# Value matmuls of the small-head attentions in two halves of the queries, and the pair of softmaxes added on GpSimd

**Profiler page.** How to read it: one execution, slowest core, us unless ns; L and a number is a source line. 1 busy time by engine, 2 the same in 40 slices (tenths; PEclk the granted TensorE clock), 3 DMA queues, 4 the chain that set the end, 5 groups by cost and what they waited for, 6 DMA issues and landing times. The chain is left out here.

```text
span 2261.9 us, 34088 instructions
## 1 busy us (share of the span) xinstructions
PE 2019.2 (89%) x10034; PEld 1326.5 (59%) x10034; DVE 1412.1 (62%) x2628; ACT 1161.4 (51%) x2103; POOL 368.1 (16%) x346
## 2 busy tenths in 40 slices
PE   5699988998799999999989985999999977987897
PEld 3344436776588888888567742444444423654775
DVE  4677734765655555554067778887887842725576
ACT  2266666776443333333454441666666665434543
POOL 3000004332211111110033341000000000001333
PEclk8699998999999999999989985999999998988998
DMA  3311001210000000000021204000000000000220
GB/s 131 105 30 30 22 8 60 84 56 19 13 7 8 7 7 7 7 5 3 8 92 70 70 10 126 16 16 15 15 15 15 15 1 1 1 1 21 90 77 37
DMA packets 44532, 74.75 MB, mean 33 GB/s; under 512 B 8256, under 2 KB 26360, under 8 KB 40840
## 3 DMA queue, kind: packets, MB, share of 16 engines
q1 hardware_dynamic: 44448, 73.70, 10.6%
HBM read 58.78 MB, written 13.92 MB: 32 GB/s over the span
## 5 line engine op out<-in xcount | busy, mean ns | idle before, releaser
L533 ACT ACTIVATE probs<-scoresT 128x512 f32<-128x512 f32 x768 | 429.5, 597 | 302.2 <-PE scoresT L634 296.0
L579 DVE TENSOR_REDUCE neg_max<-scores 128x1 f32<-128x512 f32 x768 | 488.7, 683 | 145.2 <-PE scores L628 143.1
L628 PE MATMUL scores<-k_stack,q_stack 96*128 96x512 f32 x768 | 344.7, 464 | 55.0 <-DMA k_stack<-scratch_k 55.0
L1038 PE MATMUL up_ps<-h_parts,w_up_parts 128*128 128x512 f32 x1200 | 320.7, 420 | 41.6 <-POOL w_down_parts L1236 31.8
L634 PE MATMUL scoresT<-q_stack,k_stack 128*128 128x512 f32 x768 | 330.1, 433 | 5.3 <-ACT probs L533 5.2
L1038 PEld LDWEIGHTS up_ps<-h_parts,w_up_parts 128*128 128x128 f32 x1200 | 240.7, 203 | 107.3 <-issue 40.4
L628 PEld LDWEIGHTS scores<-k_stack,q_stack 96*128 96x128 f32 x768 | 152.8, 199 | 240.9 <-DVE neg_max L579 163.0
L1174 DVE TENSOR_TENSOR hidden_parts<-hidden,hidden_parts 128x512 fp32r<-128x512 f32 x232 | 191.3, 846 | 79.1 <-ACT hidden_parts L1095 74.5
L634 PEld LDWEIGHTS scoresT<-q_stack,k_stack 128*128 128x128 f32 x768 | 144.6, 190 | 117.2 <-ACT probs L533 105.9
L1046 PE MATMUL down_ps<-hidden_parts,w_down_parts 128*128 128x512 f32 x792 | 207.6, 405 | 4.9 <-DVE hidden_parts L1174 4.4
L610 PE MATMUL values<-probs,v_group 128*32 128x512 f32 x1536 | 204.6, 604 | 8.2 <-ACT raw L539 4.3
(11 more groups left out here) (236 smaller groups left out, 2787.7 us busy)
## 6 DMA issues: line engine op xcount, KB each, us to landing
weights_of<-scratch_comb SPq DMA_DIRECT2D x25, 1024.0 KB, 4.7
scratch_q<-hi SPq DMA_DIRECT2D x16, 256.0 KB
scratch_k<-hi SPq DMA_DIRECT2D x16, 256.0 KB
q_stack<-scratch_q SPq DMA_DIRECT2D x16, 192.0 KB
k_stack<-scratch_k SPq DMA_DIRECT2D x16, 192.0 KB
q_stack<-scratch_q SPq DMA_DIRECT2D x32, 96.0 KB
k_stack<-scratch_k SPq DMA_DIRECT2D x32, 96.0 KB
w_up<-in_L_w SPq DMA_DIRECT2D x18, 128.0 KB
```

The lines of the kernel that those rows point to most:

```text
L533: nc.scalar.activation(probs[:, kt, j], st_ps[:, t % 2], ACT.Exp, scale=scale).then_inc(s["exp"].sem, 1)
L579: nc.vector.tensor_reduce(neg_max[:, gp % 2, t:t + 1], sc_ps[:, t % 4], X, ALU.max, negate=True).then_inc(s["max"].sem, 1)
L628: nc.tensor.matmul(sc_ps[:, t % 4], qs[r, gp, j, qt * P:(qt + 1) * P], ks[r, gp, j], start=True, stop=True).then_inc(s["scores"].sem, 1)
L1038: mm = nc.tensor.matmul(up_ps[:, n % 4], wup[:, q, w_part, k, t * P:(t + 1) * P], hp[:, h_part, cols(c)], start=w_part + h_part == 0, stop ...
```

**Timings so far.**

- median of 3 runs: 2263.38 us (2263.32 to 2264.3)
- the profiled execution's own time: 2263.63 us
- its span in the profile: 2261.9 us
- TensorE matmul busy: 2019.2 us (89%)
- VectorE busy: 1412.1 us (62%)
- ScalarE busy: 1161.4 us (51%)
- GpSimd busy: 368.1 us (16%)
- first to last exponential of layer 0 and 2: from 96.3 us, until 1851.5 us

**Computes.**

```python
# layer 0: 16 heads of 8 channels
p = softmax(q @ k.T * 8 ** -0.5)
out = p @ v

# layer 2: 32 heads of 4 channels, in pairs with shared values of 8 channels
attn1 = attend(q1, k1)        # softmax(q1 @ k1.T * 0.5) @ v12
attn2 = attend(q2, k2)
lam = exp(sum(lambda_q1 * lambda_k1)) - exp(sum(lambda_q2 * lambda_k2)) + LAMBDA_INIT
a = attn1 - lam * attn2
```

**Modification.** Three things change. A block of value matmuls becomes two of 256 queries each, issued after tiles 1 and 3 (the last block of the group before), 6 and 7, 9 and 11, 13 and 15, where whole blocks were issued after tiles 2, 6, 10 and 14. ScalarE copies `values` to `raw` before the exponential of tile 4, not after it. In layer 2 the values of the second softmax are multiplied by minus lambda when GpSimd gathers them (its column of ones stays), VectorE divides all four heads in one operation, and GpSimd adds the pair.

```diff
@@ -437,7 +437,7 @@
     K1 = 3 * hd
     KT = T // P
     TILES = 4 * KT
-    DIVIDE = 5 if differential else 2
+    DIVIDE = 2
     BODY = 4
     q_scr = g.scratch["q"].rearrange("(e r) t -> e r t", r=K1)
     k_scr = g.scratch["k"].rearrange("(e r) t -> e r t", r=K1)
@@ -451,7 +451,7 @@
          g.sb("max_parts", [TILES, 2, 2, P], F32) as max_parts, \
          g.sb("raw", [P, 2, T], F32) as raw, \
          g.sb("recip", [P, KT, 4], F32) as recip, \
-         g.sb("second", [P, 2, KT, 2, HD_V], F32) as pair_t, \
+         g.sb("second", [P, 2, KT, 4, HD_V], F32) as pair_t, \
          g.pb("scores", [P, 4, T], F32) as sc_ps, \
          g.pb("scoresT", [P, 2, T], F32) as st_ps, \
          g.pb("values", [P, T], F32) as o_ps, \
@@ -502,6 +502,7 @@
 
         @block.gpsimd
         def _(pool):
+            minus_lam = g.neg_lam[:].unsqueeze(2).unsqueeze(3).broadcast_to([P, KT, 4 // PAIR, HD_V])
             by_one = g.all_ones[:, 0:KT * WIDTH].rearrange("p (t j d) -> p t j d", t=KT, d=HD_V)
 
             def step(i, p):
@@ -513,8 +514,15 @@
                     for c in range(PAIR):
                         src = v_part[:, bass.ds(gi, 1), :, gp * WIDTH:(gp + 1) * WIDTH].rearrange(
                             "p i t (j d) -> p (i t) j d", d=HD_V)
-                        nc.gpsimd.tensor_tensor(dst[:, c, :, :, 0:HD_V], src, by_one, ALU.mult
+                        nc.gpsimd.tensor_tensor(dst[:, c, :, :, 0:HD_V], src, minus_lam if c else by_one, ALU.mult
                                                 ).then_inc(s["vg"].sem, 1)
+                if differential and (at := group(i, p, -1)):
+                    gi, gp, n = at
+                    pool.wait_ge(s["divide"].sem, s["divide"].at(DIVIDE * (n + 1)))
+                    out = out_part[:, bass.ds(gi, 1), :, gp * WIDTH:(gp + 1) * WIDTH].rearrange(
+                        "p i t (j d) -> p (i t) j d", d=HD_V)
+                    nc.gpsimd.tensor_tensor(out, pair_t[:, gp % 2, :, 0::2], pair_t[:, gp % 2, :, 1::2], ALU.add
+                                            ).then_inc(s["paired"].sem, 1)
 
             steps(pool, step)
 
@@ -523,21 +531,21 @@
             def step(i, p):
                 cur = group(i, p)
                 for t in range(TILES):
-                    if cur:
-                        _, _, n = cur
-                        kt, j = t // 4, t % 4
-                        act.wait_ge(s["st"].sem, s["st"].at(TILES * n + t + 1))
-                        if j == 0:
-
-                            act.wait_ge(s["pv"].sem, s["pv"].at(KT * (n - 1) + kt + 1))
-                        nc.scalar.activation(probs[:, kt, j], st_ps[:, t % 2], ACT.Exp, scale=scale
-                                             ).then_inc(s["exp"].sem, 1)
                     if t == 4 and (at := group(i, p, -1)):
                         gi, gp, n = at
                         act.wait_ge(s["pv"].sem, s["pv"].at(KT * (n + 1)))
                         act.wait_ge(s["rawT"].sem, s["rawT"].at(n - 1))
                         nc.scalar.activation(raw[:, gp % 2], o_ps[:], ACT.Identity,
                                              bias=g.den_eps(hd)).then_inc(s["raw"].sem, 1)
+                    if cur:
+                        _, _, n = cur
+                        kt, j = t // 4, t % 4
+                        act.wait_ge(s["st"].sem, s["st"].at(TILES * n + t + 1))
+                        if j == 0:
+
+                            act.wait_ge(s["pv"].sem, s["pv"].at(KT * (n - 1) + kt + 1))
+                        nc.scalar.activation(probs[:, kt, j], st_ps[:, t % 2], ACT.Exp, scale=scale
+                                             ).then_inc(s["exp"].sem, 1)
 
             steps(act, step)
 
@@ -546,27 +554,20 @@
             def divide(at, first):
 
                 gi, gp, n = at
-                done = lambda ins: ins.then_inc(s["divide"].sem, 1)
                 dve.wait_ge(s["divide"].sem, s["divide"].at(DIVIDE * n + first))
-                out = out_part[:, bass.ds(gi, 1), :, gp * WIDTH:(gp + 1) * WIDTH].rearrange(
-                    "p i t (j d) -> p (i t) j d", d=HD_V)
-                spread = [P, KT, 4 // PAIR, HD_V]
                 if first == 0:
                     dve.wait_ge(s["rawT"].sem, s["rawT"].at(n + 1))
-                    done(nc.vector.reciprocal(recip[:], rt_ps[:, :, :, HD_V]))
-                elif not differential:
-                    done(nc.vector.tensor_tensor(out, rt_ps[:, :, :, 0:HD_V],
-                                                 recip[:].unsqueeze(3).broadcast_to(spread), ALU.mult))
-                elif first == 1:
-                    done(nc.vector.tensor_scalar(recip[:, :, 1::2], recip[:, :, 1::2], g.neg_lam[:], None,
-                                                 ALU.mult))
-                elif first < 4:
-                    c = first - 2
-                    done(nc.vector.tensor_tensor(pair_t[:, c], rt_ps[:, :, c::2, 0:HD_V],
-                                                 recip[:, :, c::2].unsqueeze(3).broadcast_to(spread),
-                                                 ALU.mult))
+                    nc.vector.reciprocal(recip[:], rt_ps[:, :, :, HD_V]).then_inc(s["divide"].sem, 1)
+                    return
+                if differential:
+                    dve.wait_ge(s["paired"].sem, s["paired"].at(n - 1))
+                    out = pair_t[:, gp % 2]
                 else:
-                    done(nc.vector.tensor_tensor(out, pair_t[:, 0], pair_t[:, 1], ALU.add))
+                    out = out_part[:, bass.ds(gi, 1), :, gp * WIDTH:(gp + 1) * WIDTH].rearrange(
+                        "p i t (j d) -> p (i t) j d", d=HD_V)
+                nc.vector.tensor_tensor(out, rt_ps[:, :, :, 0:HD_V],
+                                        recip[:].unsqueeze(3).broadcast_to([P, KT, 4, HD_V]), ALU.mult
+                                        ).then_inc(s["divide"].sem, 1)
 
             def step(i, p):
                 ahead, next_, last = group(i, p, 2), group(i, p, 1), group(i, p, -1)
@@ -592,24 +593,25 @@
                                                 ALU.subtract).then_inc(s["max_split"].sem, 1)
                     if t >= TILES - 4 and last and t - (TILES - 4) < DIVIDE:
                         divide(last, t - (TILES - 4))
-                if last and DIVIDE > 4:
-                    divide(last, 4)
 
             steps(dve, step)
 
         @block.tensor
         def _(pe):
-            def values(cur, kt):
+            def values(cur, kt, part):
 
                 _, gp, n = cur
-                pe.wait_ge(s["exp"].sem, s["exp"].at(TILES * n + 4 * kt + 4))
-                if kt == 0:
+                if part == 0:
+                    pe.wait_ge(s["exp"].sem, s["exp"].at(TILES * n + 4 * kt + 4))
+                if kt == 0 and part == 0:
                     pe.wait_ge(s["raw"].sem, s["raw"].at(n))
                     pe.wait_ge(s["vg"].sem, s["vg"].at((n + 1) * PAIR))
+                q = slice(part * T // 2, (part + 1) * T // 2)
                 for j in range(4):
-                    mm = nc.tensor.matmul(o_ps[32 * j:32 * j + 32], vg[:, gp, kt, 32 * j:32 * j + 32],
-                                          probs[:, kt, j], start=kt == 0, stop=kt == KT - 1)
-                mm.then_inc(s["pv"].sem, 1)
+                    mm = nc.tensor.matmul(o_ps[32 * j:32 * j + 32, q], vg[:, gp, kt, 32 * j:32 * j + 32],
+                                          probs[:, kt, j, q], start=kt + part == 0, stop=kt + part == KT)
+                if part == 1:
+                    mm.then_inc(s["pv"].sem, 1)
 
             def step(i, p):
                 ahead, cur = group(i, p, 2), group(i, p)
@@ -650,10 +652,12 @@
                             mm = nc.tensor.transpose(rt_ps[:, qt].rearrange("p j r -> p (j r)"),
                                                      raw[:, gp % 2, qt * P:(qt + 1) * P], g.identity)
                         mm.then_inc(s["rawT"].sem, 1)
-                    if t == 2 and (at := group(i, p, -1)):
-                        values(at, KT - 1)
-                    if cur and t % 4 == 2 and t > 4:
-                        values(cur, t // 4 - 1)
+                    if t in (1, 3) and (at := group(i, p, -1)):
+                        values(at, KT - 1, t // 2)
+                    if cur and t in (6, 7):
+                        values(cur, 0, t - 6)
+                    if cur and t > 8 and t % 2:
+                        values(cur, t // 4 - 1, t % 4 // 2)
 
             steps(pe, step)
 
...
```

More of the change, by code:

```diff
@@ L525, in step @@
                 for t in range(TILES):
+                    if t == 4 and (at := group(i, p, -1)):
+                        gi, gp, n = at
+                        act.wait_ge(s["pv"].sem, s["pv"].at(KT * (n + 1)))
+                        act.wait_ge(s["rawT"].sem, s["rawT"].at(n - 1))
+                        nc.scalar.activation(raw[:, gp % 2], o_ps[:], ACT.Identity,
+                                             bias=g.den_eps(hd)).then_inc(s["raw"].sem, 1)
```

(4 more changed lines are left out.)

**Effect.** Run time went up by 0.77%.

The changed kernel takes 2280.77 us (median of 4 executions, 2279.0 to 2281.42) where the kernel before takes 2263.35 us: 17.4 us more, a ratio of 1.0077 with a 95% interval of 1.006 to 1.0095. The profiled execution took 2280.57 us, its span is 2278.8 us.

The account below looks back on a forecast made before the run. TensorE was taken as the limit: its need of 13.9 us plus 0.3 us of waiting makes a group 14.2 us. 0.33 x 32 + 0.56 x 16 = 20 us more gave 2283 us, range 2262 to 2302 us.

Parts of the forecast that it names:

- the price of a turn: Value blocks on TensorE: about 0.3 us of a block's 1.18 us is fixed; four more blocks cost 1.2 us a group.
- TensorE's need in a group: Small-head attentions, layers 0 and 2: 12.7 us of TensorE work a group before the change, 13.9 us after.
- the moved copy: Copy to raw ahead of the fifth exponential: counted only where some waiting stays, an estimated 0.3 us a group.
- The transposes: TensorE's transposes in a group of the small-head attentions: estimated at 0.4 us.
- limited to 1.2 us from the start: Waiting in a group around value blocks: halving removes most of it, at best 1.2 us a group.
- The group after: Group of 16 tiles in the small-head attentions: 14.2 us after, 0.33 us more in layer 2, 0.56 in layer 0.
- the group of layer 0: Layer 0 before the change: 13.64 us a group, from 176 exponentials in 150 us; 0.56 us more for each of 16.
- the waiting that stays: Group after the change: an estimated 0.3 us of waiting, where the copy to raw stands ahead of the fifth exponential.
- VectorE's relief: Layer 2: some 0.6 us a group leaves VectorE, counted as nothing because VectorE has slack once TensorE is the limit.

**Why the prediction was right.**

The forecast was 20 us more, 2283 us in a range of 2262 to 2302; measured were 17.4 us more, 2280.77 us. The direction, the size, the price of a turn and TensorE's need in a group were right. That the sum came out within 3 us is luck in part: two terms were off in opposite directions, and the moved copy, which the forecast took as harmless, makes the kernel as slow as the whole change does when it is made with whole blocks (2280.88 us).

**The main cause.** Halving the value blocks makes TensorE turn from full-array matmuls to 32-column matmuls and back eight times a group (four heads of one sequence) instead of four, and a turn costs 0.32 us that do not shrink with the block. Four turns more raise TensorE's own need in a group from 12.7 to 14.0 us, and that alone is as long as a whole group took before with all its waiting (13.93 us). With the halves alone the kernel took 2288.54 us, 22.9 us more than before, and a group 14.63 us. The price of a turn was the forecast's step (0.3 us, "which I only infer"), and it is now shown in three ways. A block's cost, read from the `scoresT` matmul ahead of it to the next one behind it less two plain matmuls, is 1.18, 0.75 and 0.53 us for 512, 256 and 128 queries. The two halves issued back to back take 1.66 us from scoresT to scoresT, exactly as the whole block, though they are twice the matmuls. With quarters and 14 turns a group the kernel took 2373.86 us in its one execution, 93 us more than with halves.

**The ledger of a group.** The transposes are 0.5 us by the timeline after (0.43 us for the four of `raw`, 0.09 us for the one of the maxima, each from scoresT to scoresT less two plain matmuls), where the forecast had an estimated 0.4.

| us a group | before | after |
|---|---|---|
| value blocks | 4 x 1.18 = 4.7 | 8 x 0.75 = 6.0 |
| 32 plain matmuls | 7.5 | 7.5 |
| transposes | 0.5 | 0.5 |
| TensorE's need | 12.7 | 14.0 |
| waiting, the rest | 1.2 | 0.4 |
| group, copy to copy | 13.93 | 14.40 |

Four more turns cost 1.3 us and 0.8 us of waiting come back. What the halves were able to recover was limited to 1.2 us from the start, and their price was as large as that. "Waiting, the rest" is what is left of the measured group, not a sum of waits.

**Terms that were off.** The group after was forecast at 14.2 us and is 14.4: 0.1 us more of transposes and 0.1 us more of waiting. In the other direction, the group of layer 0 was taken as 13.64 us, by the number of exponentials that started in 150 us, which holds no whole number of groups; from copy to copy it is 13.9, so layer 0 loses 0.5 us a group and not 0.56. And not all groups lose: at the end of an attention, where no scores are computed ahead, the last two distances between copies go from 12.6 and 10.3 us to 11.8 and 10.4 us. From the first to the last copy, layer 0 went from 202.4 to 208.3 us and layer 2 from 425.4 to 438.7 us, together 19.1 us. The two profiled spans differ by 16.9 us, so the rest of the kernel was 2 us shorter after, within what it differs between kernels where nothing in it was changed (1625 to 1637 us).

**What the forecast did not see.** It counted the moved copy only as part of the waiting that stays. With whole blocks and everything else of the change, the kernel took 2280.88 us, ratio 1.0056, where I had expected 2256 to 2266. So beside the moved copy the halves add nothing that the total can show (2280.77 us), and 0.2 us by the group. In layer 0, where this kernel differs from the one before only by the copy's place, a group went from 13.9 to 14.2 us: with whole blocks ScalarE has the fifth exponential to do at this point and TensorE waits for it, and the copy ahead of it makes scoresT start 0.5 us later, of which 0.2 us come back because the values no longer wait for the copy. With halves the sign turns: put back behind the exponential, the copy makes a group 14.6 us instead of 14.4, because the first half block then waits for it and starts 0.65 us after scoresT instead of 0.43 us. So the 0.47 us of a group have no single split: halves alone cost 0.7 us and the copy gives back 0.2; or the copy costs 0.3 us and the halves 0.2 more. TensorE's need of 14.0 us holds in either order; how much waiting stays on top of it depends on the copy. Why the earlier copy does not hold scoresT back in the halved kernel as it does with whole blocks was not isolated.

**VectorE's relief was rightly counted as nothing.** Moving layer 2's pair arithmetic from VectorE to GpSimd, and nothing else, left the group at 13.95 us and took 2262.92 us against 2265.79 us, ratio 0.9985 (0.9972 to 0.9998). Layers 0 and 2 lose alike, 0.5 us a group, though only layer 2 was relieved.

**What to carry to other kernels.**

Before cutting a block of matmuls of another tile shape into smaller ones, measure from the last matmul of the old shape to the first after it, take off what grows with the block's length, and multiply the rest by the number of turns: here 0.32 us each, against at most 1.2 us of waiting to be won in a group of 14 us. If small blocks are wanted for another reason, keep the number of turns: two halves of the same shape issued together cost nothing extra here. And an engine's order of work that is right for one schedule can be wrong for the next, so the place of a copy has to be tried with both; count a stage's period from an event that happens once in it, not from counts in a window.

**What the runs showed of the hardware that was not expected.**

Two half blocks back to back, sixteen records of 256 columns with sixteen small weight loads, took 1.66 us from scoresT to scoresT, as one block of eight records of 512 columns: while the matmuls stay in one tile shape, the extra instructions are hidden. The length that the trace shows of a block is not what it costs: 1.06, 0.64 and 0.43 us for 512, 256 and 128 queries are each 0.2 us above the part that grows with the queries (0.86, 0.43 and 0.22 us), and the next matmul starts before they end.

The weight loads show a part of what a turn is. TensorE's loads in the kernel with quarters, around one quarter block; the matmuls of values, scores and scoresT start at 1600.60, 1600.95 and 1601.29 us:

```profile
1600.60 0.16 PEld L611 LDWEIGHTS values<-probs,v_group 128*32 128x32 f32 x8 [0.36 <-issue]
1600.95 0.19 PEld L630 LDWEIGHTS scores<-k_stack,q_stack 96*128 96x128 f32 x1 [0.20 <-issue]
1601.06 0.19 PEld L636 LDWEIGHTS scoresT<-q_stack,k_stack 128*128 128x128 f32 x1
```

The load of scoresT starts 0.23 us before its matmul, during the matmul ahead of it. The loads of the values and of the scores behind them start with their own matmuls. So it is at all such places between 1500 and 1780 us, in this kernel and in those before and after: over a change between the full array and the 32-column matmuls no load ran ahead. How the 0.32 us divide between this and an emptying array was not measured.

Not every change of shape costs this much. A transpose of the maxima, a single matmul of shape 128*16 among full-array ones, adds 0.09 us from scoresT to scoresT, and scores (96*128) and scoresT (128*128) alternate at 0.24 us.
